# TensorE's order in an LSTM mixture: the second group's transposes ahead of the first group's three state rounds

### Which function is being tuned?

```python
def step(carry, xt):
    h, c = carry
    gates = xt @ Wi + h @ Wh + b
    i_, f_, g_, o_ = jnp.split(gates, 4, axis=-1)
    c = sigmoid(f_) * c + sigmoid(i_) * jnp.tanh(g_)
    h = sigmoid(o_) * jnp.tanh(c)
    return ((h, c), h @ Wo + bo)
...
# per choice k and expert e, on the tokens masked to that expert (8 experts, top 2, H = 128)
y = jnp.einsum('ken,nk,keno->no', mask, rw, out)
h = h + y
```

### What was edited?

In each step, `turn(1, s)` (the two transposes of the second group) is issued before the first of the first group's three state rounds; all three rounds then follow it in one call. Nothing else is changed.

```diff
                 if not end:
                     from_inputs(1, s + 1, 1 - par)
-                    from_hidden(0, s + 1, 1 - par, (0,))
                 turn(1, s)
                 if not end:
-                    from_hidden(0, s + 1, 1 - par, (1, 2))
+                    from_hidden(0, s + 1, 1 - par)
```

### Where does the old version spend its time?

How to read it: one execution, slowest core, us unless ns; L and a number is a source line. 1 busy time by engine, 2 the same in 40 slices (tenths; PEclk the granted TensorE clock), 3 DMA queues, 4 the chain that set the end, 5 groups by cost and what they waited for, 6 DMA issues and landing times.

```text
span 654.0 us, 20409 instructions
## 1 busy us (share of the span) xinstructions
PE 606.5 (93%) x8240; PEld 277.9 (42%) x8240; DVE 506.5 (77%) x1686; ACT 298.7 (46%) x862; POOL 235.7 (36%) x544
## 2 busy tenths in 40 slices
PE   6966973859999999999999999999999999999997
PEld 2433642544344444444444444444444444444443
DVE  0675879785888888888888888887888888888886
ACT  1322862432444445444544444444544454445443
POOL 1370000001444444444444444444444444444443
PEclk9977795767999999999999999999999999999999
DMA  8940000003111211211122211111112121111120
GB/s 297 382 176 2 2 1 2 3 5 64 51 51 58 61 56 55 51 55 50 55 53 63 63 54 54 51 54 50 54 55 66 55 59 50 55 51 54 51 64 19
DMA packets 34254, 41.67 MB, mean 64 GB/s; under 512 B 7256, under 2 KB 19816, under 8 KB 34160
## 3 DMA queue, kind: packets, MB, share of 16 engines
q1 hardware_dynamic: 34160, 40.37, 20.0%
HBM read 39.12 MB, written 1.25 MB: 62 GB/s over the span
## 4 chain that ended last, share of the span: by engine, by line
PE 84%; DVE 8%; issue 3%; ACT 3%; DMA 2%; SPq 0%; POOL 0%; DVEq 0%; POOLq 0%
PE quad L397 29%; PE quad L384 27%; PE quad L405 10%; PE quad L431 4%; PE quad L407 4%; PE quad L268 2%; PE quad L275 1%; DVE mix L649 1%; PE quad L341 1%; PE quad L334 1%; PE quad L310 1%; ACT w L488 1%; DVE bn L673 1%; DVE work L649 1%; DMA work<-in_patches_dram 1%
## 5 line engine op out<-in xcount | busy, mean ns | idle before, releaser
L947 POOL TENSOR_TENSOR hc<-work 128x128 f32<-128x128 f32 x256 | 124.6, 487 | 341.0 <-issue 194.3
L397 PE MATMUL quad<-w,h 128*32 128x512 f16 x3072 | 243.3, 384 | 0.7 <-DVE h L861 0.5
L384 PE MATMUL quad<-w,xm 128*32 128x512 f16 x3072 | 235.2, 383 | 0.6 <-DVE xm L871 0.6
L560 ACT ACTIVATE work<-quad 128x384 f32<-128x384 f32 (+1 forms) x512 | 182.0, 381 | 107.4 <-PE quad L397 107.4
L832 DVE SCALAR_TENSOR_TENSOR work<-work 128x256 f32<-128x256 f32 x256 | 117.7, 460 | 48.8 <-ACT work L560 48.7
L565 ACT ACTIVATE work<-quad 128x128 f32<-128x128 f32 x256 | 71.0, 277 | 154.3 <-PE quad L407 143.5
L397 PEld LDWEIGHTS quad<-w,h 128*32 128x32 f16 x3072 | 72.4, 94 | 133.9 <-DVE h L849 59.8
L861 DVE TENSOR_TENSOR h<-work,h 128x128 f16<-128x128 f32 x256 | 75.4, 295 | 28.5 <-DVE work L856 2.3
L953 POOL TENSOR_TENSOR mix<-hc 128x64 f32<-128x64 f32 x256 | 90.0, 352 | 20.1
L384 PEld LDWEIGHTS quad<-w,xm 128*32 128x32 f16 x3072 | 65.5, 96 | 61.4 <-DVE xm L871 29.7
L405 PE MATMUL quad<-cst,work 128*128 128x128 f32 x256 | 84.2, 329 | 0.3 <-ACT work L560 0.3
(11 more groups left out here) (139 smaller groups left out, 332.9 us busy)
## 6 DMA issues: line engine op xcount, KB each, us to landing
work<-scr_c SPq DMA_DIRECT2D x64, 256.0 KB, 3.2
work<-scr_m SPq DMA_DIRECT2D x64, 128.0 KB, 3.3
work<-in_patches_dram SPq DMA_DIRECT2D x4, 768.0 KB, 10.1
mix<-in_patches_dram SPq DMA_DIRECT2D x4, 768.0 KB, 11.2
w<-in_w_in_dram SPq DMA_DIRECT2D x1, 2048.0 KB, 13.3
mix<-in_w_in_dram SPq DMA_DIRECT2D x1, 2048.0 KB, 18.6
w<-in_w_hid_dram SPq DMA_DIRECT2D x1, 2048.0 KB, 19.3
out_dram<-h SPq DMA_DIRECT2D x16, 64.0 KB, 3.0
```

What stands on the lines that cost most here:

```text
L384: pe.matmul(gates(g, par)[32 * q:32 * q + 32], xm[:, par, part, 32 * e:32 * e + 32], w16[:, e, w, :], start=n == 0, stop=False)
L397: m = pe.matmul(gates(g, par)[32 * q:32 * q + 32], h16[:, 1 - par, part, 32 * e:32 * e + 32], w16[:, e, w, :], start=False, stop=n == 2)
L560: act.activation(gt[:, g, gates], gate_bank[g][par][:, gates], ACT.Tanh, scale=unscaled).then_inc(pair[ready][g], 1)
L947: pool.tensor_tensor(hc[:, cols], hs[:, par, cols], cst_s[:, half, in_half * SEQ + g * HALF:in_half * SEQ + (g + 1) * HALF], ALU.mult).the ...
```

### What were the times without the change?

| | |
|---|---|
| time, median of 3 runs | 661.87 us (661.24 to 662.20) |
| the profiled execution's own time | 655.75 us |
| its span | 654.0 us |
| busy in the span: PE, DVE, ACT, POOL | 606.5, 506.5, 298.7, 235.7 us |
| busy between 300 and 400 us: PE, DVE, ACT, POOL | 100.00, 82.02, 48.29, 43.09 us |
| granted TensorE clock from 160 us on | 1.00 of full |
| chain that ended last, share of PE | 84% |
| one step of the loop (L405 of the first group, 403.43 to 407.28) | 3.85 us |
| one step of the loop (first state round of the first group, 404.69 to 408.53) | 3.84 us |
| second group's input rounds in that step (12 matmuls) | from 404.03, 0.83 us |
| masking of the inputs on DVE in that step (L871) | from 405.27, 0.42 us |

### What happened to the run time?

New time over old: 0.9914, so faster.

| | before | after |
|---|---|---|
| time, median of 10 runs each | 661.93 us | 657.29 us |
| all runs | 661.17 to 665.23 us | 652.55 to 663.11 us |
| ratio | | 0.9914, 95% interval 0.9889 to 0.9939 |
| the profiled execution's own time, span | 655.75, 654.0 us | 658.66, 656.9 us |
| busy 300 to 400 us: PE, DVE, ACT, POOL | 100.00, 82.02, 48.29, 43.09 us | 100.00, 84.98, 49.03, 43.68 us |

What follows compares the result with a forecast made beforehand. The prediction took TensorE as the limit in the state loop, its 3.84 us step repeating some 127 times. A saving of 0.045 us a step, 127 x 0.045 = 5.7 us, gave 656.2 us, in 8 of 10 cases between 651.0 and 662.5.

Steps and rivals of the forecast that it cites:

- The transpose can start 0.2 us earlier: Second group's second transpose on TensorE: could start near 404.95 instead of 405.17, 0.2 us earlier.
- The third state round loses 0.07 us: Second group's third state round: weight loads idle 0.37 us for the low half, estimated to cost TensorE 0.07 us a step.
- VectorE is busy masking, so the low half gains about 0.1 us: Second group's low half: VectorE masks until 405.69, so it gains only about 0.1 us from transposes 0.2 us earlier.
- I take 0.045 us a step: State loop: step shortens by 0.045 us, taken from a range of 0.04 to 0.1 us.
- covers the 0.07 us loss: Second group's low half: its gain of about 0.1 us covers TensorE's 0.07 us loss in the third state round.
- the one loop: The loop through both groups, claimed to shorten by 0.04 to 0.1 us a step.
- from the second group's cell state to the end of the first group's state rounds, 1.14 to 1.20 us: Path across both groups: 0.41 + 0.21 + 0.62 = 1.24 us before, 0.10 + 0.21 + 0.62 + 0.21 = 1.14 to 1.20 us after.
- The strongest way to the other side: Second group's transposes: late cell state blocks in-order TensorE, 0.05 us a step, 668 us; slower by over 0.2%: chance 0.18.
- The 5.7 us of the forecast: Whole state loop: 127 steps x 0.045 us = 5.7 us saved, giving 656.2 us.

Runs made afterwards that it cites:

- second series: The changed kernel run once more with no edit, against the kernel before: 656.74 us median against 661.12 us, ratio 0.9933, loop 495.60 us.

### Why was the prediction right in time and sign, and wrong in one step?

The prediction was 656.2 us (651.0 to 662.5); measured were 657.29 us in the median, and 656.74 us in a second series. The main cause of the gain is that one state round of the first group, 0.21 us, no longer stands ahead of the second group's transposes. So VectorE is through with the second group's low half (the low part of its hidden state) sooner, and begins the first group's products 0.52 instead of 0.55 us after that group's tanh began. From the first input rounds to the last output the loop took 499.13 us before and 495.30 and 495.60 us after, 3.5 to 3.8 us less; 119 of its 128 steps, all at full clock, took 459.12 us before and 455.74 and 455.75 us after, 3.4 us less.

Of the 0.21 us only some 0.03 us a step comes through, as a step is as long as the longer of two loops of waits. One goes through the second group: its transposes, its low half, its third state round, which waits for that half, tanh, products, cell state. The other goes through the first group: its cell state, the transpose of it, then TensorE's work in order (output, input rounds and transposes of the second group, three state rounds), tanh, products, cell state. Before the change the first group's loop was the longer by a hair, 3.848 us against 3.840 us with its wait taken away. The change shortens the second group's loop amply, and the first group's to 3.823 us; that is the new step.

- "The transpose can start 0.2 us earlier": held, 0.21 us. "The third state round loses 0.07 us": held, the second group's three state rounds went from 0.71 to 0.65 us.
- "VectorE is busy masking, so the low half gains about 0.1 us": the size held, 0.11 us, the reason only in part, so this is partly luck. In the median of the steps between 200 and 600 us the high half of the hidden state starts 0.18 us earlier, where the transposes start 0.22 us earlier; the masking, still under way then (405.31 to 405.73 us, with the high half from 405.65), is the likely cause of that 0.04 us. The larger part was lost because the low half itself took 0.36 us instead of 0.29 us. Why it took longer stays open.
- The step that failed is the size of the gain, "I take 0.045 us a step", with the reason that the low half's earlier end "covers the 0.07 us loss". The loop shows 0.028 to 0.030 us, 3.4 to 3.8 us in all and not 5.7. That loss was not what set the step: with the wait of the third state round for the low half taken away alone, in the old order, the loop stayed at 499.00 us. With the wait for the first group's cell state taken away alone it took 497.97 us, and with both 490.96 us, a step of 3.78 us. The prediction had only the one loop, and the path that set the step ran through the other. After the change this one holds the step by itself: without its wait the changed kernel's loop fell to 491.00 us, while without the low half's wait it stayed at 495.39 us.
- The forecast path "from the second group's cell state to the end of the first group's state rounds, 1.14 to 1.20 us" instead of 1.24 us: it became 1.22 us (404.80 to 406.02). The 0.10 us between cell state and transpose that the first group had shown was not reached: the second group's transposes follow its input rounds, and start 0.76 us (first) and 0.93 us (second) behind the start of these, so TensorE came 0.19 us after the cell state. And TensorE's part of the first group's loop did not get shorter: from the end of that group's cell state to its last state matmul it took 2.12 us in the median before and after. What got shorter is VectorE's part, from the start of the tanh to the end of the cell state, from 1.295 to 1.274 us. That the low half was in the way there shows without any move of the transposes too: with the low half formed after the products, and no wait for it, the products also began 0.52 us after the tanh's start, and the part took 1.275 us. Before the change they started, in the median, 0.209 us after VectorE took up the low half, after the change 0.363 us, so that they no longer waited for VectorE. (The run with the low half behind the products was slower as a whole, loop 505.34 us, by other delays that the later low half brought and whose cause stays open.)
- The strongest way to the other side, a late cell state that blocks TensorE ahead of the second group's transposes (668 us), did not come: the cell state was done at 404.80, and the transposes began at 404.82 and 404.99, 0.17 us apart, as far apart as in a turn that waited for nothing (0.16 to 0.17 us).
- That the round's place is what counts, and not how often state rounds are interrupted, shows in both directions. Put one round later than before, with just as many interruptions, the transposes made the step 4.06 us, 0.21 us more, and the kernel 4.3% slower (688.72 us). Put one round earlier, they could give only 0.03 us, as the first group's loop then holds the step.
- The 5.7 us of the forecast and the 5.7 us that the ratio makes of 661.93 us agree partly by luck. The second series' ratio makes 4.4 us, and the loop gives 3.4 to 3.8 us. The rest is not in the loop; the scatter ahead of it, where nothing was changed and the granted clock differed from execution to execution, is large enough for it, but no run here shows that it is this.

The Trainium skill, page "Perfetto Trace Analysis", section "Optimization Strategy", advises to find the gaps on the busiest engine and to see which semaphore each waits for, and make that dependency start sooner or finish faster. Here the longest such gap, 0.37 us in the weight loads ahead of the second group's third state round, did lead to a true wait, but with that wait gone the time was the same (662.63 us, ratio 1.0025); the measurement adds that a gap's length is no measure of what it holds back.

### What carries over to other kernels?

When two groups of work alternate on a full engine, write down for each the whole loop from its state back to its state, with the other group's work that stands in it by program order; the step is the longest of these loops, and shortening one pays only down to the next. If taking away a wait gives nothing, take away the wait with the next least slack as well, alone and together, before deciding that neither matters. And when the part ahead of the loop scatters by more than the effect, compare the loops in the traces by their start times, not the totals.

### What did the runs show of the hardware that was not expected?

The granted clock ahead of the loop differs between executions of the same code: between 150 and 160 us it was 0.66 to 0.70 of full in some and 0.50 in others, and the state loop began anywhere from 150.31 to 160.84 us. The loop itself, nearly all of it at full clock, repeated to 0.3 us in two executions of the changed kernel (495.30 and 495.60 us of 128 steps), and its 119 steps that are all at full clock to 0.01 us (455.74 and 455.75 us).

A weight load that comes late can cost time behind its own transpose, though the transpose is not later. In the median of the steps the load for the first group's second transpose came 0.154 us behind the first one's in the changed kernel, and 0.057 us behind where it waited for no cell state; the transpose started 0.164 us behind the first one in both, but the output matmuls started 0.156 us after it in the one and 0.109 us in the other.
